# Token transpositions inside the last sub-chunk, weight pieces in another order, shares on GpSimd

## Chip, cores and metric

The program runs on all 8 cores of one Trainium2 chip. Each core computes 2 of the 16 batch items by itself; the cores exchange nothing. The metric is the device time in microseconds of the slowest core, the median of several executions.

## What is computed

A small vision tower of one layer: a state-space kernel makes the tokens `h`, then grouped attention with a causal mask and a mixture-of-experts step are added to them.

```
dtA = A * dt;  C' = C * (exp(dtA) - 1) / A;  V = exp(dtA[:, :, None] * ell)   # complex, 64 modes
h = 2 * Re(einsum('chn,hnl->chl', C', V))          # 16 x 192 tokens of 512
qkv = layernorm(h) @ weight_qkv.T                   # 4 groups: 4 q heads, one k, one v, D = 128
h = h + (softmax(mask(q k^T / sqrt(D))) v) @ weight_proj.T
f = layernorm(h); s = softmax(f @ router_weight.T + router_bias); w, i = top_k(s, 8)
h = h + f * sum(w) + einsum('tk,tkh->th', w, expert_bias[i])
```

## The kernel before

Every engine has its own program, written out by hand; the order within an engine is the order of the code, and semaphores join them. Nothing is scheduled by a planner.

**Sub-chunks.** The 192 tokens of an item are held as two halves of 96, and these are worked in 6 sub-chunks (`NSUB`). For each, ScalarE makes sines, VectorE multiplies tables (`tables`) and makes `cp_re` (`products`), GpSimd makes `cp_im` in `ssm_sub`: two products (L929, L931) and a subtraction (L932). TensorE multiplies both with tables (`ssm`, L462 and L464) and counts `cp_used`. ScalarE copies the result from PSUM (`store_sub`, L764); it is stored to DRAM and loaded back in another layout as tokens `H` (`load_tokens`, L415 and L420). The first two token tiles need sub-chunks 0 to 3, the third tile needs 4 and 5. The loads of the output weights (L431) stand behind the last load of `H` in SyncE's queue. Ahead of the last sub-chunk TensorE makes a Gram product of weights (L444).

**Split operands.** Matrices are held as two fp16 parts. ScalarE writes the high part of a result (`high_part`, L806), VectorE the low part (`low_part`, L1091). The weights are split in 11 pieces (`W_PIECES`), the high part by `high_weights` (L776) on ScalarE, the low part by `low_weights` (L1076) on VectorE. `SPLIT_AFTER` says behind which task's part a piece stands, on both engines. `w_split` counts weight rows that are ready.

**Tasks.** TensorE writes each task into one of 5 PSUM banks in turn (`RING`), and waits until the task 5 places earlier was evicted (`free`). The order is: transpositions of token tiles 0 and 1 (`xx`, L531), projections `A0` of the first two tiles (L540), values `V` 0, tile 2 (`XX` 2), `V` 1, projections `R0` of the third tile, and then four groups, each of: scores of both batch items (L523), projections for the next group, the output product of the group before (L606), transposition of the probabilities (`turn_probs`, L571), attention (L594 to L599).

**Moments and normalising.** VectorE takes moments of a tile (L1095 to L1097), GpSimd the inverse root (L936), VectorE normalises (L1100). Then VectorE scales the second weight set (`norm`, `scale`).

**Softmax.** VectorE masks and takes maxima (`mask_max`, L1112, L1116), ScalarE exponentials (L864), VectorE reciprocals (L1120), GpSimd the products with them (`normalise`, L942, L944, L945). In group 0 VectorE also squares output weights (L1070) between.

**The end.** For each of three tiles j: h2 (`add_tile`), moments, transposition (L685) and router logits (`logits`, L691), `route` (maximum, replacement of the top 8), ScalarE's exponential (`router_exps`, L877), `pick` (sum and weights of the top 8), TensorE turns the weights (`turn_weights`, L697), ScalarE copies them (L882), TensorE multiplies with the expert biases (`experts`, L704). `keep_busy` (L711) are products whose result nothing reads. Then the share of a tile (four small operations on `small`) scales h2 and the expert sum, and the output is stored.

## Time and profile before

| | before |
|---|---|
| median of 3 executions (185.32 to 185.84) | 185.73 us |
| the profiled execution, its own time | 182.93 us |
| its span, from the first to the last instruction | 180.9 us |
| TensorE busy in the span | 154.1 us (85%) |
| VectorE busy | 136.4 us (75%) |
| ScalarE busy | 114.7 us (63%) |
| GpSimd busy | 55.1 us (30%) |
| granted TensorE clock, mean (core 3) | 0.950 |

The profile is of core 3, the slowest of the eight; their spans are 179.9 to 180.9 us. Times in it count from the span's start. PE is TensorE, DVE VectorE, ACT ScalarE, POOL GpSimd, SP SyncE. A busy share is an average over stages that have different limits, so the rows further down are taken from single stages. Line numbers such as L1076 are those of the kernel before.

### The profile page before, as it was taken

How to read it: one execution, taken by the hardware profiler on the slowest of the kernel's cores; microseconds unless marked ns; L12 is line 12 of the kernel's file. 1: busy time of each engine (PE TensorE's matmuls, PEld its weight loads, DVE VectorE, ACT ScalarE, POOL GpSimd, SP SyncE). 2: the span in 40 equal slices, each digit the busy share in tenths (PEclk: the TensorE clock that was granted, in tenths of full speed). 3: DMA queues.
4: the chain of work that ended last, by engine and by line, in shares of the span. 5: the costliest groups of instructions: out<-in, count | busy, mean ns of one | idle time of the engine just before them, and what ended most of it. 6: DMA issues, size and time to landing. Idle time of an engine off the chain costs nothing.

```text
span 180.9 us, 3650 instructions; the slowest of 8 cores (179.9 to 180.9 us)
## 1 busy us (share of the span) xinstructions
PE 154.1 (85%) x1358; PEld 100.6 (56%) x1358; DVE 136.4 (75%) x389; ACT 114.7 (63%) x260; POOL 55.1 (30%) x72
## 2 busy tenths in 40 slices
PE   0068649975989998999999999999999999999980
PEld 0025447765978658656366546476555554546750
DVE  1999999999989767899899495476837292736853
ACT  3069895997952178799777965289906396711450
POOL 2530289999620100095000710003500007102340
PEclk9999955897899999999999999999999999999995
DMA  5999991124422699300000000000000000000013
GB/s 98 299 331 323 328 290 44 39 53 95 72 52 53 192 301 317 127 0 0 0 4 0 0 4 0 0 2 5 0 0 0 0 4 0 0 0 0 4 58 116
DMA packets 9569, 14.50 MB, mean 80 GB/s; under 512 B 6928, under 2 KB 7440, under 8 KB 8528
## 3 DMA queue, kind: packets, MB, share of 16 engines
q1 hardware_dynamic: 9296, 14.01, 26.4%
q10 hardware_dynamic: 256, 0.26, 0.5%
q8 instruction: 11, 0.18, 0.4%
q14 instruction: 6, 0.05, 0.1%
HBM read 12.70 MB, written 1.57 MB: 79 GB/s over the span
## 4 chain that ended last, share of the span: by engine, by line
PE 49%; DVE 29%; ACT 7%; issue 6%; POOL 5%; DMA 2%; DVEq 1%
PE four L540 14%; PE four L606 13%; PE four L523 7%; ACT P L864 5%; DVE w_arena L1076 3%; DVE phase L1013 2%; PE four L594 2%; POOL P L942 2%; DVE four L1024 2%; PE four L599 2%; POOL P L944 2%; DVE cp_re L1001 2%; PE four L598 2%; DVE cp_re L1027 2%; PE four L571 2%
## 5 line engine op out<-in xcount | busy, mean ns | idle before, releaser
L540 PE MATMUL four<-xT,w_arena 128*128 128x384 f16 (+2 forms) x300 | 40.1, 294 | 0.3 <-DVE xT L1091 0.3
L540 PEld LDWEIGHTS four<-xT,w_arena 128*128 128x128 f16 x300 | 26.9, 98 | 12.6 <-DVE xT L1091 0.4
L606 PE MATMUL four<-wp_arena,oT 128*128 128x512 f16 x144 | 32.4, 379 | 0.0
L942 POOL TENSOR_TENSOR P<-P,rec 128x512 f32<-128x512 f32 x8 | 9.2, 1150 | 73.6 <-DVE rec L1120 73.6
L864 ACT ACTIVATE P<-P,nmx,alpha 128x128 f32<-128x128 f32 (+1 forms) x48 | 23.8, 498 | 3.7 <-DVE nmx L1116 3.5
L606 PEld LDWEIGHTS four<-wp_arena,oT 128*128 128x128 f16 x144 | 14.0, 98 | 15.8
L462 PE MATMUL four<-cosine,cp_re 64*64 64x64 f32 x192 | 15.7, 262 | 3.4 <-POOL cp_im L932 3.4
L1076 DVE SCALAR_TENSOR_TENSOR w_arena<-w_arena,w_scale 128x1024 f16<-128x1024 f32 (+2 forms) x11 | 16.2, 1477 | 1.8 <-ACT w_arena L776 1.6
L462 PEld LDWEIGHTS four<-cosine,cp_re 64*64 64x64 f32 x192 | 13.8, 165 | 5.2 <-issue 2.5
L1091 DVE SCALAR_TENSOR_TENSOR PT<-four,PT 128x512 f16<-128x512 f32 (+1 forms) x16 | 8.9, 616 | 8.6 <-ACT PT L806 8.6
L464 PE MATMUL four<-phase,cp_im 64*64 64x64 f32 x192 | 15.4, 257 | 0.0
L806 ACT ACTIVATE PT<-four 128x512 f16<-128x512 f32 (+1 forms) x16 | 7.6, 546 | 11.3 <-PE four L571 11.3
L806 ACT ACTIVATE oT<-four 128x512 f16<-128x512 f32 (+1 forms) x16 | 7.6, 490 | 10.5 <-PE four L599 10.4
L1091 DVE SCALAR_TENSOR_TENSOR oT<-four,oT 128x512 f16<-128x512 f32 (+1 forms) x16 | 8.3, 550 | 7.9 <-ACT oT L806 7.8
L464 PEld LDWEIGHTS four<-phase,cp_im 64*64 64x64 f32 x192 | 14.1, 172 | 0.0
L776 ACT ACTIVATE w_arena<-w_arena,w_scale 128x1024 f16<-128x1024 f32 (+2 forms) x11 | 13.1, 1221 | 0.9 <-ACT S L764 0.9
L929 POOL TENSOR_TENSOR cp_u<-xc,phase 128x512 f32<-128x512 f32 x6 | 9.9, 1650 | 10.8 <-DVE phase L1013 10.3
L1112 DVE CUSTOM_DVE_ANT_0 P<-four,cst 128x128 f32<-128x128 f32 (+1 forms) x48 | 11.8, 308 | 0.2 <-PE four L523 0.2
L482 PE MATMUL four<-tab,turned_rates 32*128 32x384 bf16 x60 | 8.6, 447 | 3.2 <-DVE phase L1013 1.4
L806 ACT ACTIVATE qT<-four 128x256 f16<-128x256 f32 (+1 forms) x32 | 8.4, 324 | 4.5 <-PE four L540 4.5
L523 PE MATMUL four<-kT,qT 128*128 128x128 f16 (+1 forms) x144 | 10.3, 228 | 1.0 <-DVE qT L1091 0.6
L936 POOL TENSOR_TENSOR rstd<-rstd,cst 128x1 f32<-128x1 f32 x6 | 3.6, 592 | 24.8 <-DVE rstd L1097 24.8
(180 smaller groups left out, 309.4 us busy)
## 6 DMA issues: line engine op xcount, KB each, us to landing
wp_arena<-in_wp SPq DMA_DIRECT2D x4, 1024.0 KB, 11.5
w_arena<-in_wq SPq DMA_DIRECT2D x3, 1280.0 KB, 21.0
w_arena<-in_wq SPq DMA_DIRECT2D x1, 2304.0 KB, 13.8
ssm_out<-S SPq DMA_DIRECT2D x10, 64.0 KB, 1.8
H<-ssm_out SPq DMA_DIRECT2D x4, 128.0 KB, 3.5
out<-z SPq DMA_DIRECT2D x2, 256.0 KB, 2.0
tab<-in_phase_constants SPq DMA_DIRECT2D x1, 384.0 KB, 6.4
par<-in_par SPq DMA_DIRECT2D x1, 336.0 KB, 5.0
```

The source lines that it names most:

```text
L462: pe.matmul(o, pair_at(cp_re[rows, n % CP_SLOTS], s).rearrange("p q r -> p (q r)"), pair_at(cosine[rows, sub(n), A_LEN:], s), start=True, ...
L464: mm = pe.matmul(o, pair_at(cp_im[rows, n % CP_SLOTS], s).rearrange("p q r -> p (q r)"), pair_at(phase[rows, sub(n), A_LEN:], s), start=Fa ...
L523: mm = pe.matmul(b, lhs_of(i, l), rhs_of(i, r), start=(i == 0 and c == 0), stop=(last and i == n - 1 and c == 2))
L540: mm = pe.matmul(b[:, 0:cols.stop - cols.start], w_parts[:, row, l, k, :], xT[:, r, k, cols], start=(l + r + k == 0), stop=(r == 1 and k = ...
L606: mm = pe.matmul(acc[j][:, :], oT[:, l, h, j * P:(j + 1) * P], wp[:, g * QPG + h, r, :], start=(g == 0 and h == 0 and c == 0), stop=(g == ...
L776: act.activation(w_parts[:, r0:r1, 0], w_f32[:, r0:r1], ACT.Copy, scale=w_scale[:, 0:1] if r0 < ROWS0 else w_scale[:, 1:2]).then_inc(w_hi, 1)
L806: ins = act.activation(out_, in_of(of(task)), ACT.Copy, scale=scale)
L864: e = act.activation(t, t, ACT.Exp, bias=nmx[:, b2, i:i + 1], scale=alpha[:, min(g, 1):min(g, 1) + 1], accum_out=sums[:, b2, i:i + 1])
L942: pool.tensor_tensor(P0[:, b2], P0[:, b2], rec[:, b2, 0:QPG].unsqueeze(2).broadcast_to([P, QPG, S0]), ALU.mult)
L1076: dve.scalar_tensor_tensor(out=w_parts[:, r0:r1, 1], in0=w_f32[:, r0:r1], scalar=w_scale[:, 0:1] if r0 < ROWS0 else w_scale[:, 1:2], in1=w ...
L1091: ins = dve.scalar_tensor_tensor(out=to, in0=in_of(of(task)), scalar=s, in1=leading, op0=ALU.mult, op1=ALU.subtract)
L1112: ins = dve.tensor_tensor_reduce(o, s, m, 1.0, -3e38, ALU.add, ALU.max, mx[:, b2, c:c + 1])
```

## The change

It has four parts.

1. For the last sub-chunk GpSimd makes only the two products of `cp_im`; the subtraction is VectorE's, behind its last `products`. On VectorE the low weight pieces 0 and 1, which stood ahead of the token moments, stand behind them: piece 0 behind `norm(1)`, piece 1 behind the low parts of the two token tiles.
2. TensorE transposes token tiles 0 and 1 between the two halves of the last sub-chunk instead of behind it, and ScalarE evicts these transpositions ahead of the copy of the last sub-chunk.
3. Low weight piece 6 moves on VectorE from behind `V` 1 to between the masks of the two batch items in group 0; ScalarE keeps its place for the high part. TensorE's projections wait for their own weight row instead of all rows of the group.
4. At the end, shares are made tile by tile: those of tiles 0 and 1 on GpSimd, of tile 2 on VectorE, with tile 2's shift of h2 on GpSimd. The pick of tile 1 stands ahead of the routing of tile 2, the exponential of tile 1 ahead of the scaling of tile 0, and TensorE spreads four filler products between the turned weights and `experts`, where three stood in a row.

```diff
@@ tensor
                 ssm(n, range(BLK // 2))
                 if n + 3 < NSUB:
                     wrapped_phases(n + 3)
+                if n == NSUB - 1:
+                    xx(0)
+                    xx(1)
                 ssm(n, range(BLK // 2, BLK))
-            xx(0)
-            xx(1)
...
                 if g < NKV - 1:
-                    pe.wait_ge(w_split, row_end(g + 1))
                     for j in range(QPG + 1):
+                        pe.wait_ge(w_split, row_end(g) + j + 1)
                         project(("A", g + 1, j), row_end(g) + j, slice(0, PT))
...
             pe.wait_ge(free, len(TASKS))
-            keep_busy(3)
             turn_weights(1)
+            keep_busy(2)
+            experts(1)
+            keep_busy(1)
             turn_weights(2)
-            experts(1)
+            keep_busy(1)
             experts(2)
@@ scalar
             act.preload_act_table(ACT.Exp)
-            store_sub(5)
             for task in TASKS[0:2]:
                 high_part(task)
+            store_sub(5)
...
+                    if task == ("V", 1):
+                        high_weights(6)
...
             copy_h(2)
+            router_exps(1)
             scale_first_experts()
-            router_exps(1)
+            copy_weights(1)
             router_exps(2)
-            copy_weights(1)
             copy_weights(2)
@@ gpsimd
                 pool.wait_ge(cos_made, n + 1)
+                if n == NSUB - 1:
+                    pool.tensor_tensor(to, x_of(1, n, xc), a_of(cosine, n), ALU.mult).then_inc(last_im_parts, 1)
+                    return
...
+            own(share_of(0))
             root(1, f_var, f_rstd, TT - 1)
+            own(scale_and_shift(0))
+            share_of(1).then_inc(second_share, 1)
             pool.wait_ge(scaled, 1)
             pool.tensor_tensor(z[:, 0, :], z[:, 0, :], h2[:, 0, :], ALU.add).then_inc(first_made, 1)
+            pool.wait_ge(last_share, 1)
+            scale_and_shift(TT - 1).then_inc(last_added, 1)
@@ vector
                 products(n)
-            for n in range(2):
-                low_weights(n)
+            last_im = cp_im[:, (NSUB - 1) % CP_SLOTS]
+            dve.wait_ge(last_im_parts, 1)
+            dve.tensor_tensor(last_im, last_im, cp_u[:, :, :], ALU.subtract).then_inc(im_made, 1)
...
             norm(1)
+            low_weights(0)
             for task in TASKS[0:2]:
                 low_part(task)
+            low_weights(1)
             low_weights(2)
...
                 mask_max(g, 0)
+                if g == 0:
+                    low_weights(6)
                 mask_max(g, 1)
...
             route(1)
+            pick(1)
+            invert(1)
             route(2)
-            pick(1)
             pick(2)
-            share()
-            add_last_share()
+            invert(2)
+            share_last()
             finish(1)
             finish_last()
```

The new functions are these; `invert(j)` is the reciprocal of `small[:, 1]` of one tile.

```
def share_of(j):                                     # GpSimd
    s = [small[:, i, j:j + 1] for i in range(8)]
    pool.wait_ge(picked, j + 1)
    pool.wait_ge(inverted, j + 1)
    own(pool.tensor_tensor(s[5], s[4], s[3], ALU.mult))
    own(pool.tensor_tensor(s[5], s[5], rstd[:, 1, 1, j:j + 1], ALU.mult))
    pool.tensor_scalar(s[6], s[5], 1.0, None, ALU.add, ALU.bypass)
    return pool.tensor_scalar(s[7], mv[:, 1, j, 0:1], s[5], -1.0, ALU.mult, ALU.mult)

def scale_and_shift(j):                              # GpSimd
    return pool.tensor_scalar(h2[:, j, :], h2[:, j, :], small[:, 6, j:j + 1], small[:, 7, j:j + 1], ALU.mult, ALU.add)
```

Three places in the engines' order follow. Each row is a line of the program, the instruction, what it writes and reads, and in brackets the semaphores it waits for. The first is VectorE between the last `products` (writes `cp_re`) and the second weight scale; `w_arena` is a low weight piece, `stat` and `mv` are moments, `xn` the normalised tile, `xT` a tile's low part. Before:

```order
L1027 TENSOR_TENSOR cp_re<-cp_re,four 128x512 [waits dve1]
L1076 SCALAR_TENSOR_TENSOR w_arena<-w_arena,w_scale 128x2x512 [waits w_hi] x2
L1095 BN_STATS stat<-H 128x6 [waits h1_in,h0_in]
...
L1097 TENSOR_SCALAR rstd<-mv 128x1 [waits dve1]
L1100 TENSOR_SCALAR xn<-H,mv,rstd 128x512 [waits x_rstd] x2
L1037 TENSOR_REDUCE nrm<-four 128x1 [waits rows_squared,gram_full]
L1001 TENSOR_TENSOR nrm<-nrm,second_rows 128x1 [waits dve1]
L1042 TENSOR_SCALAR nrm<-nrm 128x1 [waits dve1]
L1091 SCALAR_TENSOR_TENSOR xT<-four,xT 128x4x128 [waits part_hi] x2
L1076 SCALAR_TENSOR_TENSOR w_arena<-w_arena,w_scale 128x512 [waits w_hi]
```

And in the change (its own line numbers):

```order
L1050 TENSOR_TENSOR cp_re<-cp_re,four 128x512 [waits dve1]
L1228 TENSOR_TENSOR cp_im<-cp_im,cp_u 128x512 [waits last_im_parts]
L1118 BN_STATS stat<-H 128x6 [waits h1_in,h0_in]
...
L1120 TENSOR_SCALAR rstd<-mv 128x1 [waits dve1]
L1123 TENSOR_SCALAR xn<-H,mv,rstd 128x512 [waits x_rstd] x2
L1060 TENSOR_REDUCE nrm<-four 128x1 [waits rows_squared,gram_full]
L1024 TENSOR_TENSOR nrm<-nrm,second_rows 128x1 [waits dve1]
L1065 TENSOR_SCALAR nrm<-nrm 128x1 [waits dve1]
L1099 SCALAR_TENSOR_TENSOR w_arena<-w_arena,w_scale 128x2x512 [waits w_hi]
L1114 SCALAR_TENSOR_TENSOR xT<-four,xT 128x4x128 [waits part_hi] x2
L1099 SCALAR_TENSOR_TENSOR w_arena<-w_arena,w_scale 128x2x512 [waits w_hi]
L1099 SCALAR_TENSOR_TENSOR w_arena<-w_arena,w_scale 128x512 [waits w_hi]
```

Two pieces went from ahead of the first moments to behind `nrm`, one ahead of and one behind the `xT` rows, and a subtraction (`cp_im`) came where they stood.

The second place is VectorE around the first masks of group 0. `128x3x512` is piece 6, `qT` and `kT` are the low parts of the third tile, `P,mx` the masks, `nmx` ends those of one batch item. Before:

```order
L1091 SCALAR_TENSOR_TENSOR V<-four,V 128x512 [waits part_hi]
L1076 SCALAR_TENSOR_TENSOR w_arena<-w_arena,w_scale 128x3x512 [waits w_hi]
L1091 SCALAR_TENSOR_TENSOR qT<-four,qT 128x2x64 [waits part_hi] x4
L1091 SCALAR_TENSOR_TENSOR kT<-four,kT 128x2x64 [waits part_hi]
L1112 ISA P,mx<-four,cst 128x128 [waits full]
...
L1116 TENSOR_SCALAR nmx<-mx,minus_alpha 128x6 [waits free]
L1112 ISA P,mx<-four,cst 128x128 [waits full]
```

And in the change:

```order
L1114 SCALAR_TENSOR_TENSOR V<-four,V 128x512 [waits part_hi]
L1114 SCALAR_TENSOR_TENSOR qT<-four,qT 128x2x64 [waits part_hi] x4
L1114 SCALAR_TENSOR_TENSOR kT<-four,kT 128x2x64 [waits part_hi]
L1135 ISA P,mx<-four,cst 128x128 [waits full]
...
L1139 TENSOR_SCALAR nmx<-mx,minus_alpha 128x6 [waits free]
L1099 SCALAR_TENSOR_TENSOR w_arena<-w_arena,w_scale 128x3x512 [waits w_hi]
L1135 ISA P,mx<-four,cst 128x128 [waits full]
```

Piece 6 stands behind the first `nmx`, and nothing is left between the low part of `V` and those of `qT`.

The third is TensorE behind the logits of tile 2. `lg` rows turn weights, `wT` rows are `experts`, `wp_arena` rows fillers. Before:

```order
L691 MATMUL four<-rw_centred,hT 128x64 [waits hT_ready]
L691 MATMUL four<-rw_centred,hT 128x64 x3
L711 MATMUL four<-wp_arena 128x512 [waits free]
L711 MATMUL four<-wp_arena 128x512 x2
L697 MATMUL four<-cst,lg 64x128 [waits picked] x2
L704 MATMUL four<-eb,wT 128x256 [waits wt_ready]
L704 MATMUL four<-eb,wT 128x256
L704 MATMUL four<-eb,wT 128x256 [waits wt_ready]
L704 MATMUL four<-eb,wT 128x256
```

And in the change:

```order
L694 MATMUL four<-rw_centred,hT 128x64 [waits hT_ready]
L694 MATMUL four<-rw_centred,hT 128x64 x3
L700 MATMUL four<-cst,lg 64x128 [waits picked,free]
L714 MATMUL four<-wp_arena 128x512 x2
L707 MATMUL four<-eb,wT 128x256 [waits wt_ready]
L707 MATMUL four<-eb,wT 128x256
L714 MATMUL four<-wp_arena 128x512
L700 MATMUL four<-cst,lg 64x128 [waits picked]
L714 MATMUL four<-wp_arena 128x512
```

Tile 1's turn and `experts` now stand ahead of tile 2's turn, with fillers between.

## Rows read from the trace of the kernel before

**Rows 1.** Busy time of each engine in one stretch; PEclk is the granted clock

```profile
95.00:143.40 48.40, 48.40 (x297) 27.50 (x295) 30.78 (x95) 30.20 (x89) 7.83 (x12) 1.00 0.00 1
```

**Rows 2.** Chain of work that ended last, around the token moments: start, us, what

```profile
45.79 2.15 DVE w_arena L1076 x2
47.94 1.27 issue
```

**Rows 3.** Load of sub-chunk 3's tokens into H: issue, time to landing

```profile
L415 SPq DMA_DIRECT2D H<-ssm_out x1: 316/316/316, 44.7 to 44.7; - x1
DMA to landing us min/median/max: 3.2/3.2/3.2
```

**Rows 4.** TensorE, the last sub-chunk's stretch and the second tile's transposition

```profile
49.25:51.35 2.10, 2.10 (x66) 1.00 0.29 67
...
52.81 0.66 PE L531 MATMUL four<-cst,xn 128*128 128x128 f32 x4 [0.34 <-DVE xn L1100]
```

**Rows 5.** Timelines of VectorE and TensorE: start, us, operation, [idle before, releaser]

```profile
68.87 1.82 DVE L1076 SCALAR_TENSOR_TENSOR w_arena<-w_arena,w_scale 128x1536 f16<-128x1536 f32 x1 [0.85 <-ACT w_arena L776]
...
71.04 2.20 PE L523 MATMUL four<-kT,qT 128*128 128x128 f16 x32 [0.60 <-DVE qT L1091]
```

**Rows 6.** Softmax of group 0 on VectorE, GpSimd, TensorE; last row the chain's, group 3

```profile
76.88 0.19 DVE L1120 RECIPROCAL rec<-sums 128x6 f32<-128x6 f32 x1 [0.43 <-ACT P L864]
...
81.94 1.60 POOL L944 TENSOR_TENSOR P<-P,rec 128x256 f32<-128x256 f32 x1
...
83.95 0.44 PE L571 MATMUL four<-cst,P 128*128 128x128 f32 x2 [0.19 <-POOL P L945]
...
153.39 0.57 POOL P L944
```

**Rows 7.** The end, on VectorE, ScalarE, TensorE and GpSimd, and one stretch of GpSimd

```profile
171.46 0.15 DVE L1277 TENSOR_SCALAR small<-top 128x1 f32<-128x1 f32 x1
...
172.27 0.31 ACT L877 ACTIVATE four<-lg,small 128x64 f32<-128x64 f32 x1
...
172.52 0.81 PE L711 MATMUL four<-wp_arena 128*128 128x512 f16 x3
174.33 0.30 PE L697 MATMUL four<-cst,lg 128*64 128x128 f32 x1 [0.19 <-DVE lg L1285]
...
174.62 1.07 PE four L704 x4
...
175.72 0.75 ACT L894 ACTIVATE four<-four,small 128x512 f32<-128x512 f32 x1 [0.79 <-PE four L704]
...
172.52 1.26 POOL L989 TENSOR_TENSOR z<-z,h 128x512 f32<-128x512 f32 x1
...
169.20:170.30 1.10, 0.87 (x4) 1.00 0.00 0
```

**Rows 8.** GpSimd's subtractions for sub-chunks 4 and 5

```profile
41.88 1.26 POOL L932 TENSOR_TENSOR cp_im<-cp_im,cp_u 128x512 f32<-128x512 f32 x1
...
46.06 2.15 POOL L932 TENSOR_TENSOR cp_im<-cp_im,cp_u 128x512 f32<-128x512 f32 x1
```

**Rows 9.** Output weight loads, their landing, and two places behind that need data

```profile
58.34 3.11 SPq L431 DMA_DIRECT2D wp_arena<-in_wp  x4
...
DMA to landing us min/median/max: 6.8/11.5/15.1
...
60.53 0.68 DVE L1095 BATCH_NORM_STATS2 stat<-H 128x6 f32<-128x512 f32 x1
...
68.98 1.07 ACT L792 ACTIVATE PT<-wp_arena 128x1024 f32<-128x1024 f32 x1
```

**Rows 10.** TensorE behind two waits in the sub-chunks, and the clock behind the second

```profile
39.10 0.34 PE L462 MATMUL four<-cosine,cp_re 64*64 64x64 f32 x4 [1.16 <-POOL cp_im L932]
...
43.28 0.47 PE L462 MATMUL four<-cosine,cp_re 64*64 64x64 f32 x4 [2.09 <-POOL cp_im L932]
...
43.50:46.50 3.00, 3.00 (x61) 3.00 (x60) 2.97 (x5) 3.00 (x4) 2.92 (x3) 0.50 0.60 108
```

More of the change, by code:

```diff
@@ L257, in vit_tower @@
         cp_used, s_made = sem("cp_used"), sem("s_made")
+        last_im_parts = sem("last_im_parts")
         gram_full, rows_squared, squares_full, norms, bounds, scales = (
@@ L267, in vit_tower @@
             sem(s) for s in ("h_turned", "hT_ready", "lg_full", "top_ready", "rest_ready", "all_exp"))
-        inverted, first_made = sem("inverted"), sem("first_made")
-        picked, shares, scaled, last_added, wt_full, wt_ready, eb_full, out_made = (
-            sem(s) for s in ("picked", "shares", "scaled", "last_added", "wt_full", "wt_ready", "eb_full", "out_made"))
+        inverted, first_made, second_share, last_share = (
+            sem(s) for s in ("inverted", "first_made", "second_share", "last_share"))
+        picked, scaled, last_added, wt_full, wt_ready, eb_full, out_made = (
+            sem(s) for s in ("picked", "scaled", "last_added", "wt_full", "wt_ready", "eb_full", "out_made"))
         block = ctx.enter_context(nc.Block())
@@ L366, in pieces @@
             return o_pieces(part, task[2]), OUT_EVAC
-        SPLIT_AFTER = {("V", 0): ("rows", 5), ("V", 1): ("rows", 6), ("T", 0, 3): ("rows", 7), ("V", 2): ("rows", 8),
+        SPLIT_AFTER = {("V", 0): ("rows", 5), ("T", 0, 3): ("rows", 7), ("V", 2): ("rows", 8),
                        ("A", 2, 1): ("rows", 9), ("A", 2, 2): ("rows", 10), ("A", 3, 1): ("output", 4), ("A", 3, 2): ("output", 5)}
@@ L892, in scale_second_experts @@
                 act.wait_ge(eb_full, 2)
-                act.wait_ge(shares, 1)
+                act.wait_ge(second_share, 1)
                 act.activation(acc[1][:, :], acc[1][:, :], ACT.Identity, scale=small[:, 3, 1:2],
@@ L979, in _ @@
                 root(1, f_var, f_rstd, j)
-            pool.wait_ge(picked, 1)
-            pool.wait_ge(inverted, 1)
-            own(pool.tensor_tensor(small[:, 5, 0:1], small[:, 4, 0:1], small[:, 3, 0:1], ALU.mult))
-            own(pool.tensor_tensor(small[:, 5, 0:1], small[:, 5, 0:1], rstd[:, 1, 1, 0:1], ALU.mult))
-            pool.tensor_scalar(small[:, 6, 0:1], small[:, 5, 0:1], 1.0, None, ALU.add, ALU.bypass)
-            own(pool.tensor_scalar(small[:, 7, 0:1], mv[:, 1, 0, 0:1], small[:, 5, 0:1], -1.0, ALU.mult, ALU.mult))
+            def share_of(j):
[9 more added lines that the diff above has]
+            own(share_of(0))
             root(1, f_var, f_rstd, TT - 1)
-            own(pool.tensor_scalar(h2[:, 0, :], h2[:, 0, :], small[:, 6, 0:1], small[:, 7, 0:1], ALU.mult, ALU.add))
+            own(scale_and_shift(0))
+            share_of(1).then_inc(second_share, 1)
             pool.wait_ge(scaled, 1)
             pool.tensor_tensor(z[:, 0, :], z[:, 0, :], h2[:, 0, :], ALU.add).then_inc(first_made, 1)
+            pool.wait_ge(last_share, 1)
+            scale_and_shift(TT - 1).then_inc(last_added, 1)
         @block.vector
@@ L1286, in pick, with invert, share_last @@
                                          op0=ALU.is_lt, op1=ALU.mult, accum_out=small[:, 4, j:j + 1]).then_inc(picked, 1)
-            def share():
-                s = [small[:, i, 1:TT] for i in range(8)]
-                dve.reciprocal(s[3], s[1])
+            def invert(j):
+                dve.reciprocal(small[:, 3, j:j + 1], small[:, 1, j:j + 1]).then_inc(inverted, 1)
+            def share_last():
+                s = [small[:, i, TT - 1:TT] for i in range(8)]
+                dve.wait_ge(inverted, TT)
                 dve.wait_ge(picked, TT)
-                tt(s[4], s[4], rstd[:, 1, 1, 1:TT], ALU.mult)
-                tt(s[5], s[4], s[3], ALU.mult)
+                stt(s[5], s[4], s[3], rstd[:, 1, 1, TT - 1:TT], ALU.mult, ALU.mult)
                 dve.tensor_scalar(s[6], s[5], 1.0, None, ALU.add, ALU.bypass)
-                dve.scalar_tensor_tensor(out=s[7], in0=mv[:, 1, 1:TT, 0], scalar=-1.0, in1=s[5],
-                                         op0=ALU.mult, op1=ALU.mult).then_inc(shares, 1)
-            def add_last_share():
-                j = TT - 1
-                dve.wait_ge(shares, 1)
-                dve.tensor_scalar(h2[:, j, :], h2[:, j, :], small[:, 6, j:j + 1], small[:, 7, j:j + 1],
-                                  ALU.mult, ALU.add).then_inc(last_added, 1)
+                dve.scalar_tensor_tensor(out=s[7], in0=mv[:, 1, TT - 1, 0:1], scalar=-1.0, in1=s[5],
+                                         op0=ALU.mult, op1=ALU.mult).then_inc(last_share, 1)
             def finish_last():
@@ L1325, in _ @@
             pick(0)
-            dve.reciprocal(small[:, 3, 0:1], small[:, 1, 0:1]).then_inc(inverted, 1)
+            invert(0)
             add_tile(2)
```

1 line of the change is left out of this document (added).

## The prediction

> **What bounds the kernel now.** I read the chain of work that ended last first, because it names the engine in turn, then the timelines of the single engines at the places the diff touches. Two kinds of stretch alternate. From 95.0 to 143.4 us TensorE is busy for 48.40 of 48.40 us [rows 1]: nothing in the diff shortens that, so any shift that arrives at 95 us is handed on to the end. The three edited places lie outside it, and each has another bound.
>
> Place one, 44 to 54 us. After its last product VectorE runs two low weight pieces, and only then the token moments. The chain has the two pieces from 45.79, then a stretch of 1.27 us from 47.94 before the moments at 49.21 [rows 2]. 47.94 is when the tokens are there: the last load of H was issued at 44.7 and landed 3.2 us later [rows 3]. So the tokens lie ready 1.2 to 1.3 us before VectorE looks at them. TensorE meanwhile does the last sub-chunk in the 2.1 us from 49.25, then waits for each normalised tile; the second transposition starts at 52.81 [rows 4].
>
> Place two, 66 to 84 us. TensorE's first scores at 71.04 had waited 0.60 us for low parts of qT that stood behind the 1.82 us low piece 6 on VectorE [rows 5]. Then softmax: masks, exponentials, reciprocals, GpSimd's products, and TensorE's second transposition of probabilities at 83.95 waits for GpSimd [rows 6]. The reciprocal of the first batch item at 76.88 had waited only 0.43 us for ScalarE; before that VectorE was busy throughout. VectorE with 0.43 us of slack, then GpSimd, bounds this stretch.
>
> Place three, the end. The chain goes: routing of tile 2, its exponential, the pick, two turned weight tiles, experts(1), ScalarE's scaling of acc[1] at 175.72, then the last sums and stores [rows 7].
>
> **The change, part by part.** The profiled execution took 182.93 us with a span of 180.9; its median is 185.73. I make the sum on the profiled one and carry the difference over unchanged.
>
> *The last cp_im.* GpSimd's subtraction took 2.15 us at 46.06, beside VectorE's low pieces, and 1.26 us one sub-chunk earlier [rows 8]. VectorE now does it; nearest row, its own 128x512 sums, 0.69 us. It ends near 46.8, long before the tokens at 47.94 and before TensorE, busy with sub-chunk 4 and a Gram product, reaches the last sub-chunk at 49.25. Earlier readiness buys nothing and the 0.69 us costs nothing; without the 1.2 us of idle VectorE it would cost 0.69. The Trainium skill ("GPSIMD Engine Reference", Specifications) says that GpSimd shares its SBUF interfaces with VectorE and contends with VectorE instructions that have two SBUF inputs. The trace agrees with 2.15 against 1.26 us. By that rule the removed overlap is real, but the sum is the same with or without it, as TensorE is the later one.
>
> *Tokens ahead of the pieces.* Moments start at about 48.0 instead of 49.21, so both normalised tiles and both transpositions come 1.2 us earlier, the second at 51.6. Bounds: 0 if the load lands later, 1.27 by the row. But half of the last sub-chunk now stands behind the transpositions: half of its 2.0 us (the 2.1 of [rows 4] less the drain of the last product), 1.0 us. Router sums and the first projection follow it. Net there: -1.2 + 1.0 = **-0.2 us**. Pieces 0 and 1 (1.28 us each alone) fit: piece 0 ends near 53.3 and the first projection starts near 54.1; piece 1 ends near 55.7 and the third projection starts near 56.8. What is late next is the third tile. VectorE took its moments at 60.53 [rows 9]; two pieces more are ahead of them (+2.4), everything starts 1.2 earlier, and I estimate 0.8 of its waits in that stretch as filled: 60.9, so the tile is ready at about 63.2 (62.8 before, by the same 0.4), just when TensorE turns to it. No margin, so little more than -0.2 can come through here.
>
> *The copy behind the transposition evictions.* The last sub-chunk ends 1.0 us after 52.1 instead of 51.3, so its copy, stores and loads are 1.85 us later. The output weights behind them go from 58.34 to 60.2; the first lands 6.8 us after issue, at 67.0, and ScalarE wants it at 68.98 [rows 9]. The last tokens land by 60.2, and VectorE's moments, 60.53 before, come near 60.9. Both are covered, by 1.9 and 0.7 us; uncovered, each microsecond would go straight through.
>
> *Low piece 6 behind the first masks.* Gain: the 0.60 us wait of the scores goes, as low parts follow ScalarE's copies at once. With -0.2 that makes the scores 0.8 us earlier. Loss: 1.74 us (1.82 less the overlap with its successor) now stand between the masks of the two batch items, ahead of the first reciprocal. Its slack of 0.43 us takes part of it. At the reciprocal: -0.8 + 1.74 - 0.43 = **+0.5 us**. GpSimd follows at once, so the second transposition comes at 84.45 instead of 83.95. Bounds: -0.8 if the reciprocal had slack for all of it (the 76.88 row excludes that), +0.9 without slack. From there every row to 95 us hangs on its predecessor, and the +0.5 goes on into the busy stretch. Per-row waits of the projections: piece 6 is done near 74.5 and wanted at 76.5, so nothing.
>
> *The end.* Tile 1's top value was ready at 171.61, but its exponential ran at 172.27, behind the scaling of acc[0] [rows 7]. Now it goes first, the pick is done at 172.4 (0.6 earlier than that exponential allows), and the weights of tile 1 are turned behind the logits at 172.5, where the fillers stood. Copy, then experts(1) at 173.2 for 1.06 us, one filler of 0.22, and tile 2's turn at 174.45 against 174.33 before. Its copy ends at 175.1, and the scaling of acc[1] follows there instead of at 175.72: **-0.6 us**. GpSimd's queue behind it: shares of tile 1 from 172.5 to 173.6 (four small rows in 1.1 us for tile 0), its sum of 1.26 us until 174.85, then the last shift, for which I take the same 1.26 as the upper bound: done by 176.1, and VectorE wants it at 176.6. Cover 0.5 us or more. Bounds: 0 if GpSimd or the turn of tile 2 is late, -0.9 if the fillers cost nothing.
>
> Sum: +0.5 - 0.6 = **-0.1 us**, 182.8 for the profiled execution, 185.6 on the median. Less than 0.3% (0.56 us) cannot be told from no change.
>
> **The rivals.**
> 1. *Cheaper middle, faster.* GpSimd's 128x256 product took 1.60 us at 81.94 beside a VectorE square, and 0.57 us in the last group [rows 6]. If the shift parts the two, up to 1.0 us goes and the +0.5 becomes -0.5: 185.73 - 0.5 - 0.6 = 184.6. Against it: squares and reciprocals move together, so their overlap should stay. By the page cited above the pair contends only while both run, which would give this time only if they part.
> 2. *The clock falls, slower.* TensorE finishes its first transposition of probabilities 0.8 us earlier and gets the second 0.5 us later: 1.5 us idle instead of the 0.19 at 83.95 [rows 6]. The gap of 2.09 us before 43.28 was followed by a granted clock of 0.50 (1.2 GHz), in which four products took 0.47 us; behind a gap of 1.16 us they took 0.34 [rows 10]. Behind the long gap the slow stretch lasted some 3 us (to the last rows of that sub-chunk, near 46.5); the same here loses 1.5: 185.6 + 1.5 = 187.1. It decides from gaps between those two. For it: 1.5 lies between. Against: the projections ahead of it are dense, the small products ahead of 41.2 are not. The Trainium skill ("TensorE: Matmul & The Clock Gate", Part 1) has the throttled state as the default that activity releases; the 0.50 behind the long gap agrees.
> 3. *GpSimd late at the end.* Were its last shift 1.1 us later than I have it, 0.6 beyond the cover, the -0.6 would go: 185.73 + 0.5 = 186.2. For it: six operations in series, five of them new there. Against: the cover.
> 4. *Tokens not ready.* If the last load lands near 49.2, the first edit yields only the +1.0 of the split sub-chunk, in place of -0.2: 185.6 + 1.2 = 186.8. Against it: the landing row.
>
> **How the numbers follow.** Forecast 0.46 (own range 185.2 to 186.0), rival 1 0.18, rival 2 0.10, rival 3 0.12, rival 4 0.08, others 0.06. Faster: rival 1, a fifth of the forecast's case (a tail of -0.9 with a middle of +0.3), half of the rest, 0.30. Slower: rivals 2 and 4, about half of 3, a little of the forecast and half of the rest, 0.28. Same: 0.42. The range, 184.6 to 187.0, reaches to rivals 1, 3 and 4 and just short of 2.
>
> **What would show it.** The moments start near 48.0 and the first projection within 0.3 us ahead of its old 54.34. The first scores start with no wait; the first reciprocal comes near 77.4 straight behind a square; the second transposition of probabilities comes near 84.45 with about 1.5 us of idle TensorE ahead, at full clock. Between the scores' start and that transposition 12.9 us become about 14.2. The scaling of acc[1] follows the fillers' old place (172.52) after 2.6 us instead of 3.2. I am wrong if the middle shift is negative, if the clock row shows 0.5 behind 84 us, or if the last sum waits for GpSimd.

## The result, and the profile after

The changed kernel takes **185.93 us** in the median of 20 executions (lowest 185.11); the kernel before, run in turn with it, 185.68 (lowest 182.47). The ratio of comparable executions is **1.0144, 95% interval 1.0107 to 1.0181**: slower, where I had forecast no measurable change. Some executions, whatever the kernel (4 of these 20), have cores of one die or both at a clock of 0.80 to 0.87 and spans of some 200 us; they are left out of everything that follows, which leaves 16 of the changed kernel, with a median of 185.78 us. The ratio compares these 16 with chiefly the quicker executions of before, so it is much larger than the distance of the medians. Of the 20 executions of before 5 took 182.5 to 182.8 us, and all others over 185.1; of the 16 of after none is below 185.1. What the change has done is to take away the quick executions: a typical one is only 0.1 to 0.4 us slower (185.78 against 185.68 here, and against 185.40 over all executions of before). So the first thing to explain is why there are two groups at all; the prediction never asked.

The spans by core of the profiled execution (185.48 us) answer half of it:

```profile
core 0: 180.2 us, clock 0.960
core 1: 183.2 us, clock 0.957
core 2: 181.8 us, clock 0.960
core 3: 179.6 us, clock 0.970
core 4: 180.3 us, clock 0.988
core 5: 183.3 us, clock 0.958
core 6: 179.5 us, clock 0.953
core 7: 179.9 us, clock 0.976
```

Five cores lie near 180 us, two 3 us above, one (core 2) between. The kernel's time is that of its slowest core, so one such core in eight sets it. Below I call a core *long* if its span is above 181.2 us. Over all 63 executions of before that were made for the comparisons 93 of 504 core spans are long (18%), all of them above 182.3 us. Of after 38 of 128 are long (30%), 29 of them above 182.3.

Busy time by stretches, first core 0, then core 1 of the changed kernel. Columns: stretch, us, then PE, PEld, DVE, ACT, POOL busy, granted clock, DMA share, GB/s:

```profile
43.00:46.50 3.50, 3.50 (x61) 3.38 (x58) 2.62 (x5) 3.48 (x5) 2.09 (x2) 0.52 0.51 88
46.50:48.00 1.50, 1.50 (x30) 1.50 (x28) 0.71 (x2) 1.46 (x3) 0.00 (x0) 1.00 0.04 6
48.00:51.00 3.00, 2.31 (x44) 1.83 (x42) 2.45 (x8) 1.26 (x2) 1.36 (x2) 1.00 0.23 52
51.00:54.00 3.00, 3.00 (x49) 2.74 (x50) 2.93 (x7) 1.94 (x4) 0.00 (x0) 1.00 0.27 44
54.00:57.00 3.00, 3.00 (x30) 2.68 (x29) 2.86 (x8) 0.77 (x2) 0.00 (x0) 1.00 0.19 44
```

```profile
43.00:46.50 3.50, 3.50 (x91) 3.43 (x86) 2.80 (x5) 3.48 (x5) 2.25 (x2) 1.00 0.53 94
46.50:48.00 1.50, 1.50 (x42) 1.40 (x39) 0.73 (x2) 1.46 (x3) 0.00 (x0) 1.00 0.09 15
48.00:51.00 3.00, 0.99 (x12) 0.62 (x7) 2.44 (x8) 1.43 (x2) 1.35 (x2) 1.00 0.19 46
51.00:54.00 3.00, 3.00 (x39) 2.71 (x39) 2.94 (x6) 1.24 (x3) 0.00 (x0) 0.56 0.27 44
54.00:57.00 3.00, 3.00 (x17) 2.56 (x17) 2.79 (x8) 0.68 (x2) 0.00 (x0) 0.50 0.19 44
```

Read the clock column downwards. Core 0 runs at half clock (0.52, 1.2 GHz for most of the stretch) at 43 to 46.5 us and is back at full clock behind. Core 1 goes the other way: full clock (61 against 91 matmuls in the first stretch), so it is ahead; then TensorE is busy for only 0.99 of 3.00 us; then it falls to 0.50 and does 17 products in the 3 us in which core 0 does 30. I call cores of the first kind *late*, of the second *early*. What core 1's TensorE did in between:

```profile
47.85 0.33 PE L466 MATMUL four<-phase,cp_im 64*64 64x64 f32 x4
49.85 0.66 PE L533 MATMUL four<-cst,xn 128*128 128x128 f32 x4 [1.67 <-DVE xn L1123]
50.84 0.67 PE L533 MATMUL four<-cst,xn 128*128 128x128 f32 x4 [0.34 <-DVE xn L1123]
...
53.40 1.97 PE L647 MATMUL four<-rw,cst 128*128 128x64 f32 x8
...
55.55 2.72 PE L542 MATMUL four<-xT,w_arena 128*128 128x256 f16 x12
```

It waits 1.67 us for the first normalised tile at the place to which the change moved the transpositions. On core 0 that wait is 0.35 us, the router's sums take 1.10 us, and the first projection starts at 53.72. On core 1 the sums take 1.97, the projection starts at 55.55, and the first scores at 72.76, 3.1 us behind core 0's.

The rest of core 0, which answers to [rows 5], [rows 6] and [rows 7]: VectorE, GpSimd and TensorE in the softmax of group 0, then the end.

```profile
75.58 1.22 DVE L1093 SCALAR_TENSOR_TENSOR oT<-wp_arena 128x1024 f32<-128x1024 f32 x1
...
76.83 0.19 DVE L1143 RECIPROCAL rec<-sums 128x6 f32<-128x6 f32 x1
...
81.90 1.60 POOL L954 TENSOR_TENSOR P<-P,rec 128x256 f32<-128x256 f32 x1
...
69.66 2.69 PE L525 MATMUL four<-kT,qT 128*128 128x128 f16 x36
...
81.94 0.60 PE L573 MATMUL four<-cst,P 128*128 128x128 f32 x4
83.91 0.66 PE L573 MATMUL four<-cst,P 128*128 128x128 f32 x4 [1.37 <-POOL P L955]
```

```profile
174.94 0.73 ACT L901 ACTIVATE four<-four,small 128x512 f32<-128x512 f32 x1
...
172.65 0.59 PE L714 MATMUL four<-wp_arena 128*128 128x512 f16 x2
173.17 1.13 PE L707 MATMUL four<-eb,wT 64*128 64x256 f32 x4
...
174.46 0.27 PE L700 MATMUL four<-cst,lg 128*64 128x128 f32 x1
...
175.26 0.77 POOL L1003 TENSOR_SCALAR h<-h,small 128x512 f32<-128x512 f32 x1 [0.38 <-DVE small L1327]
```

The scores start without a wait, the second transposition of probabilities waits 1.37 us, and the scaling of acc[1] runs straight behind the turned weights of tile 2.

**The span, split at three events.** For the five cores of after that did not fall, and the eight of the profiled execution before, none of which fell:

| stretch | before | after | forecast |
|---|---|---|---|
| start of the first projection (median) | 53.79 | 53.49 (-0.30) | -0.2 |
| from there to the second transposition of probabilities | 29.61 | 30.19 (+0.58) | +0.7 |
| from there to the end of the span (core 0) | 97.07 | 96.29 (-0.78) | -0.6 |
| sum | | -0.50 | -0.1 |

The second and third rows hold within 0.1 us on every core that is counted. The first is less certain: in a second profile of before (next section) the median start is 53.47 on the cores that did not fall, so the gain there is 0.3 us or nothing, and the sum lies between -0.5 and -0.2. Over all executions the core spans that are not long have the same median in both kernels, 180.2 us. So cores that don't fall did about what was forecast. What makes the kernel slower is the fall in the others; a part of the time that lies outside the span adds to it (last section).

### The profile page after: what moved, and what is told of

It is laid out like the page before. It is cut to its first block, busy times and chain, and to the rows that moved or that the text cites. A ratio compares the mean times of both kernels' runs of the same rounds, so it can differ in the third digit from the quotient of the medians.

```text
span 183.2 us, 3671 instructions; the slowest of 8 cores (179.5 to 183.3 us)
## 1 busy us (share of the span) xinstructions
PE 156.2 (85%) x1359; PEld 101.8 (56%) x1359; DVE 136.3 (74%) x389; ACT 114.7 (63%) x260; POOL 54.5 (30%) x76
## 4 chain that ended last, share of the span: by engine, by line
PE 52%; DVE 23%; POOL 10%; ACT 6%; DMA 4%; issue 3%; DVEq 0%; ACTq 0%; POOLq 0%
PE four L542 17%; PE four L608 13%; PE four L525 6%; ACT P L871 3%; DVE w_arena L1099 3%; DVE P L1135 2%; PE four L596 2%; POOL P L952 2%; PE four L601 2%; POOL P L954 2%; PE four L600 2%; POOL cp_u L936 2%; PE four L573 2%; DMA H<-ssm_out 2%; PE four L694 1%
## 5 line engine op out<-in xcount | busy, mean ns | idle before, releaser
L542 PE MATMUL four<-xT,w_arena 128*128 128x384 f16 (+2 forms) x300 | 41.4, 300 | 0.3 <-DVE xT L1114 0.3
L542 PEld LDWEIGHTS four<-xT,w_arena 128*128 128x128 f16 x300 | 27.6, 101 | 13.2 <-DVE xT L1114 0.4
L464 PE MATMUL four<-cosine,cp_re 64*64 64x64 f32 x192 | 14.8, 253 | 4.1 <-POOL cp_im L942 4.1
L464 PEld LDWEIGHTS four<-cosine,cp_re 64*64 64x64 f32 x192 | 12.9, 156 | 6.0 <-issue 3.6
L1099 DVE SCALAR_TENSOR_TENSOR w_arena<-w_arena,w_scale 128x1024 f16<-128x1024 f32 (+2 forms) x11 | 15.1, 1384 | 1.0 <-ACT w_arena L781 1.0
L466 PE MATMUL four<-phase,cp_im 64*64 64x64 f32 x192 | 14.4, 245 | 0.0
L1114 DVE SCALAR_TENSOR_TENSOR qT<-four,qT 128x256 f16<-128x256 f32 (+1 forms) x32 | 9.7, 349 | 4.8 <-ACT qT L811 4.7
L466 PEld LDWEIGHTS four<-phase,cp_im 64*64 64x64 f32 x192 | 13.0, 161 | 0.0
```

Source lines behind the costliest of these rows:

```text
L464: pe.matmul(o, pair_at(cp_re[rows, n % CP_SLOTS], s).rearrange("p q r -> p (q r)"), pair_at(cosine[rows, sub(n), A_LEN:], s), start=True, ...
L466: mm = pe.matmul(o, pair_at(cp_im[rows, n % CP_SLOTS], s).rearrange("p q r -> p (q r)"), pair_at(phase[rows, sub(n), A_LEN:], s), start=Fa ...
L542: mm = pe.matmul(b[:, 0:cols.stop - cols.start], w_parts[:, row, l, k, :], xT[:, r, k, cols], start=(l + r + k == 0), stop=(r == 1 and k = ...
L1099: dve.scalar_tensor_tensor(out=w_parts[:, r0:r1, 1], in0=w_f32[:, r0:r1], scalar=w_scale[:, 0:1] if r0 < ROWS0 else w_scale[:, 1:2], in1=w ...
L1114: ins = dve.scalar_tensor_tensor(out=to, in0=in_of(of(task)), scalar=s, in1=leading, op0=ALU.mult, op1=ALU.subtract)
```

## Experiments

Two theories. **Clock:** TensorE's idle ahead of the token transpositions lets the granted clock fall, in cores that come there early. **Order:** the moved work itself costs (half a sub-chunk behind the transpositions). "Long" counts core spans above 181.2 us. For before the median is 185.40 us and 93 of 504 are long, for the changed kernel 185.78 us and 38 of 128.

**Before again.** The kernel before, unchanged.

> The kernel before, unchanged, to see how often one of its cores is 3 us longer than the others. Clock theory (TensorE's idle time ahead of the token transpositions lets its clock fall to 0.50 behind them, in some cores of some executions, and this costs 2.5 to 4 us there): some executions have all eight spans below 181.5 us and others one or more cores at 182.5 to 184, at most 1 core in 6, always with the 0.50 stretch somewhere between 50 and 60 us. Order theory (the loss is in the moved work itself): all spans of before within 1 us, and 0.50 only near 43 to 47 us. Time against before: ratio 1.000 within 0.005 by both.

Measured: 185.42 (6 executions), ratio 1.0109 (0.998 to 1.024), although nothing was changed: a kernel with two groups differs from itself by this much in six executions. Its profiled execution (185.82 us) had one long core, core 2 with 183.8 us:

```profile
43.00:46.50 3.50, 3.50 (x93) 3.43 (x90) 3.47 (x5) 3.50 (x4) 3.42 (x3) 1.00 0.51 94
...
48.00:51.00 3.00, 1.97 (x64) 1.83 (x63) 2.86 (x8) 2.25 (x3) 0.66 (x2) 1.00 0.21 49
51.00:54.00 3.00, 2.33 (x14) 2.10 (x14) 2.06 (x7) 1.40 (x3) 0.68 (x1) 0.77 0.45 90
54.00:57.00 3.00, 3.00 (x16) 2.44 (x16) 2.86 (x8) 0.00 (x0) 0.00 (x0) 0.50 0.25 42
```

Its waits on TensorE in that stretch:

```profile
47.87 0.34 PE L462 MATMUL four<-cosine,cp_re 64*64 64x64 f32 x4 [0.57 <-POOL cp_im L932]
...
51.33 0.66 PE L531 MATMUL four<-cst,xn 128*128 128x128 f32 x4 [1.36 <-DVE xn L1100]
52.32 0.88 PE L531 MATMUL four<-cst,xn 128*128 128x128 f32 x4 [0.34 <-DVE xn L1100]
```

The same fall, in the kernel before, and in the upper group: an early core idles 0.57 us for GpSimd's cp_im in the last sub-chunk and 1.36 and 0.34 us for the normalised tokens. Cores 1, 6 and 7 were early as well, with the same waits, and did not fall. All 52 of the 63 executions of before that have a long core took over 184.9 us. The upper group of before is thus the same fall, seen in one profile and in the spans of the rest.

**Tokens behind.** The transpositions go back behind the whole last sub-chunk; all else as changed.

```
                 if n == NSUB - 1:
-                    xx(0)
-                    xx(1)
                 ssm(n, range(BLK // 2, BLK))
+            xx(0)
+            xx(1)
```

> The change with the two token transpositions put back behind the whole last sub-chunk; all else as changed. Clock theory: in the cores that reach the last sub-chunk early, TensorE has 1.0 us more work ahead of its wait, the wait shrinks from 1.3 to 1.9 us to 0.3 to 0.9, and the clock falls in fewer cores (under 1 in 10 instead of 1 in 4); in the other cores the first projection starts within 0.4 us of where it does in the change, since the sub-chunk no longer stands behind the transpositions. Median execution 1.5 to 2.5 us below the change. Order theory: the same share of cores above 182.5, median within 0.5 us of the change.

Measured: 183.03 (12 executions), 4 of 96 long; ratio 0.9999 (0.993 to 1.007), now against the quick group of before. Four early cores wait 0.7 to 1.2 us for the tokens, and none falls. The median drops by 2.75 us against the changed kernel.

Not all of this is the clock. The expectation had the first projection of the late cores within 0.4 us of the changed kernel's; it starts 1.1 us earlier on cores of either kind (median 52.42 against 53.49). That is the half sub-chunk behind the transpositions, which the prediction had at +1.0. Half of it reaches the end: cores that are not long have a median span of 179.65 us over all executions, against 180.2. So the order costs 0.5 us, and the missing falls are the rest.

**Fill the gap.** 24 products into an unused bank ahead of the moved transpositions.

```
                 if n == NSUB - 1:
+                    for w in row_blocks(row_end(1), row_end(1) + 6):
+                        pe.matmul(bank[3][:, 0:P], w, w, start=True, stop=True)
                     xx(0)
```

> The change with 24 products of 128x128 on weight bits, read by nobody, ahead of the two token transpositions: about 1.4 us of TensorE work. Clock theory: where TensorE waited 1.3 to 1.9 us the wait shrinks to under 0.5 and the clock no longer falls, no core above 182; where it waited 0.35 us the fillers push the transpositions about 1.0 us later. Slowest core near 181 to 182, median 2 us or more below the change. Order theory: 0.5 to 1.0 us slower than the change in all cores, and the share of cores above 182.5 is unchanged.

Measured: 183.70 (6 executions), 8 of 48 long, but none above 182.0 and no fall in the profiled one. Its early cores wait 0.65 us at most for both tiles of tokens together. The one with the longest wait, core 7:

```profile
48.00:51.00 3.00, 2.35 (x30) 1.90 (x27) 2.42 (x9) 1.16 (x2) 1.36 (x2) 1.00 0.23 52
51.00:54.00 3.00, 3.00 (x50) 2.75 (x49) 3.00 (x5) 1.77 (x3) 0.00 (x0) 1.00 0.24 38
54.00:57.00 3.00, 3.00 (x30) 2.68 (x29) 2.86 (x8) 0.77 (x2) 0.00 (x0) 1.00 0.23 53
```

This is the cleanest test: the order of work is that of the changed kernel, only the idle is filled, and 2.1 us of its median are gone, although work was added. Late cores pay for the 24 products (they take 1.39 us, from 47.84 to 49.23 on core 0, an early one): their first projections start at 53.9 to 54.6 us.

**Piece 6 back** (its halves where they were before).

> The change with low piece 6 (and its high part's place) as before, behind the low part of V 1. Both theories: from the start of the first scores to the second transposition of probabilities 12.9 us instead of 14.25, the scores 0.6 us later, so this transposition about 0.6 to 0.7 us earlier relative to the first projection. Clock theory: the same share of cores with the 0.50 stretch behind 50 us as in the change (about 1 in 4), so the median gains only the 0.6. Order theory: the gain is the larger part of the loss, 1.5 us or more.

Measured: 184.76 (11 executions), 20 of 88 long; two of four early cores fell, behind waits of 2.4 and 2.8 us. On all eight cores the stretch from projection to second transposition is 29.6 us again, the same as before, so piece 6 costs +0.58 us net where I had +0.7. The median gained 1.0 us, more than the 0.6 that the clock theory had.

**The wait without the work.** The transpositions stand behind the last sub-chunk, and only the wait for their tokens is left between its halves.

```
                 if n == NSUB - 1:
-                    xx(0)
-                    xx(1)
+                    pe.wait_ge(xn_ready, 2)
                 ssm(n, range(BLK // 2, BLK))
+            xx(0)
+            xx(1)
```

> The changed kernel with the two token transpositions behind the whole last sub-chunk, but with the wait for both centred tokens left between its halves, so the idle of TensorE is kept and no work is moved. Clock theory (the idle itself lets the granted clock fall behind it): as in the changed kernel, one core span in five above 182.3 us, median 185.3 to 186.0, falls to 0.50 behind 51 us in cores that were at full clock at 43 to 46.6 us. Order theory (the loss lies in the moved transpositions, their bank and the copies behind them): like the kernel with the transpositions behind and no wait, median about 183.0, at most one core span in twenty above 182.3.

> The kernel that keeps the wait between the halves and moves no work, again, since few executions of its first look can be compared. Clock theory: undisturbed executions at 184.5 to 186.2 us, long cores in one span in five. Order theory: 183.

Measured over both: 184.41 to 186.75 (5 of 10 executions can be used, median 185.68), 18 of 40 long, 14 of them above the 182.3 us of the expectation. In the profile of the second, three of its five early cores fell, behind waits of 2.3 to 2.9 us, and none of three late ones. An early core, then a late one:

```profile
43.00:46.50 3.50, 3.50 (x87) 3.43 (x83) 2.58 (x5) 3.48 (x5) 2.04 (x2) 1.00 0.53 87
...
48.00:51.00 3.00, 0.19 (x6) 0.19 (x8) 2.42 (x9) 0.77 (x1) 1.36 (x2) 1.00 0.26 57
51.00:54.00 3.00, 3.00 (x42) 2.88 (x39) 1.71 (x4) 0.60 (x1) 0.00 (x0) 0.63 0.21 33
54.00:57.00 3.00, 3.00 (x17) 2.65 (x16) 2.84 (x4) 1.77 (x3) 0.00 (x0) 0.50 0.09 20
```

```profile
43.00:46.50 3.50, 3.50 (x71) 3.38 (x67) 2.93 (x5) 3.26 (x4) 2.37 (x2) 0.61 0.58 104
...
48.00:51.00 3.00, 1.82 (x45) 1.57 (x42) 2.41 (x8) 1.60 (x2) 1.36 (x2) 1.00 0.22 52
51.00:54.00 3.00, 2.81 (x48) 2.74 (x48) 2.23 (x6) 0.98 (x2) 0.00 (x0) 1.00 0.27 44
```

Same program, same order of work; the idle differs (2.9 and 1.4 us), and only the first core falls. Two other early cores idled 2.1 and 2.5 us and did not.

With the sequence on TensorE of "tokens behind" (183.03) the wait alone gives 2.65 us back. But that is not the price of the fall alone, as the wait also delays every core: the five that did not fall start their first projection at 54.29 us (median) against 52.42 and have spans of 181.0 against 179.4. So up to 1.6 us are the wait itself, and some of the long cores just above 181.2 come from it. What shows the fall here is the clock column. Together with "fill the gap" it puts the order theory out as the cause of the long cores; the 0.5 us of order above remain.

**Before with the DVE subtraction alone.** GpSimd's last subtraction goes to VectorE, ahead of the two low pieces, which stay ahead of the tokens; nothing else is changed.

> The kernel before with one part of the change alone: DVE subtracts the last imaginary product, the rest stands as before, the two first weight pieces are still made ahead of the tokens. In the kernel before, a core at full clock at 43 to 46.6 us waits about 2.1 us for that product in the middle of the last sub-chunk and 1.4 us for the centred tokens behind it. If only the first of these idles makes the clock fall, no core falls here and the median is 182.5 to 183.3 us. If any idle of TensorE between 46 and 52 us does it, the waits now lie together ahead of the token transpositions (2.5 to 3.5 us), a core span in five or more is above 182.3 us and the median stays at 185.2 to 186.0.

> The kernel before with the DVE subtraction alone, again, for the same reason. In its first look every core that had waited 1.8 us or more for centred tokens fell to 0.50 behind 51 us (5 of 8) and no other. If that holds, undisturbed executions lie at 185.2 to 186.2 us, with a third or more of the core spans above 182.3, more than in the kernel before (15 in 100).

Measured over both: 185.27 to 185.81 (5 of 11 executions can be used, median 185.41), 21 of 40 long, the largest share of all. The expectation puts the wait for cp_im in the middle of the last sub-chunk at 2.1 us; that one stands a sub-chunk earlier, at the 2.09 of [rows 10], and the one meant here is the 0.57 us shown above. It is gone, and in its place every early core idles 1.79 us ahead of the first transposition instead of 1.36; the expectation had 2.5 to 3.5. The idle of the stretch has not grown in sum (2.13 us with the second tile's wait, 2.27 before), but its longest piece has. In the first profiled execution all five early cores fell; in the second two of four, with the same idle. Its cores 5 and 6:

```profile
50.58 0.66 PE L532 MATMUL four<-cst,xn 128*128 128x128 f32 x4 [1.79 <-DVE xn L1104]
```

```profile
50.55 0.66 PE L532 MATMUL four<-cst,xn 128*128 128x128 f32 x4 [1.79 <-DVE xn L1104]
```

Core 5 stays at 1.00, core 6 has 0.65 at 51 to 54 us and 0.50 behind. So the fall is a chance for each core, not a switch. The Trainium skill ("TensorE: Matmul & The Clock Gate", Part 1) says of a kernel's start that the number of matmuls at the low clock differs from run to run of the same kernel, by how the start happens to lie to a monitor of activity that runs free. The two cores agree with that, in the middle of a kernel; no trace here shows the monitor itself.

**Both undone.** Transpositions behind, piece 6 back; VectorE's subtraction, tokens ahead of pieces and the tail kept.

> The changed kernel with two of its parts undone: the first two token transpositions stand behind the whole last sub-chunk, and low piece 6 is made where it was before. The DVE subtraction of the last imaginary product, the tokens ahead of the pieces and the whole tail are kept. If the two losses are independent (the clock that falls behind the idle ahead of the token transpositions; 0.6 us of the span from the wait of the second transposition of probabilities), they add: cores without a long span at 179.0 to 179.4 us against 180.2 in the kernel before, at most one core span in ten above 182.3, median 182.0 to 182.8 us, ratio of like executions 0.993 to 0.998. If piece 6 costs only in executions whose TensorE is early anyway, the median stays at the 183.0 us of the kernel with the transpositions alone moved back.

> The kernel with the transpositions behind the last sub-chunk and piece 6 back, unchanged, for more executions of it: the first look gave 182.21 us beside 185.43 of the kernel before, and no core above 182.3 us in 48. If the idle ahead of the token transpositions (0.7 to 1.1 us there, in cores at full clock at 43 to 46.6 us) is too short to let the clock fall, again no long core in at least 40 spans and a median of 181.9 to 182.6 us. If the first look was luck, long cores as often as in the kernel before (15 in 100) and a median above 184.

Measured: **182.21 and 182.43** (6 and 12 executions; before in turn with them 185.43 and 185.41), 6 of 144 long. The intervals of the ratio, 0.981 to 1.008 and 0.992 to 1.006, set it against the quick group of before; in the medians it gains 3.0 to 3.2 us, as 12 of its 18 executions have no long core. Nine early cores in two profiled executions waited 0.3 to 1.2 us, none fell. One with the longest wait:

```profile
48.00:51.00 3.00, 1.81 (x42) 1.44 (x37) 2.42 (x8) 1.39 (x2) 1.36 (x2) 1.00 0.21 50
51.00:54.00 3.00, 2.70 (x23) 2.27 (x24) 2.93 (x7) 1.98 (x4) 0.00 (x0) 1.00 0.25 40
```

The expectation's "no long core" was too strong: 3 of the 96 spans of the second run are above 182.3 us. None of these was profiled, so what happened in them is open. Cores that are not long have a median span of 179.3 us, against 180.2 before.

**The same with the old tail.**

> The same kernel as the one with the transpositions behind and piece 6 back, but with the whole tail as before (one share for the two last tiles, all three ahead of the last shift, experts and fillers in the old order). The prediction gave the tail 0.6 us. If it is so, this one is 0.4 to 0.8 us slower than the other, in its median and in the median span of its cores without a long one (179.6 to 180.0 us). If GpSimd's shift or the second tile's activation took the gain back, the two agree within 0.2 us.

Measured: 182.92 (4 executions), 0 of 32 long. Two cores that reach the second transposition of probabilities at the same 83.13 us (core 7 here, core 0 of "both undone") end at 180.1 and 179.4: the tail is worth **0.7 us**; by the medians of the times it is 0.5. The cores' median span is 180.15 us, just above the 179.6 to 180.0 expected, and so level with before (180.2). VectorE's subtraction, the tokens ahead of the pieces and the transpositions' evictions ahead of the last copy are what this kernel keeps of the change; they thus shorten no core that does not fall. What they bring is that cores hardly fall: 0 of 32 against 93 of 504.

**The router's sums in the gap.** "Both undone", with the eight products of the sums ahead of the transpositions.

> The same kernel with the eight products of the router's sums (1.0 us of TensorE) ahead of the two token transpositions, where early cores wait 0.7 to 1.1 us for the centred tokens, in place of behind them. If TensorE's idle there is on the path, early cores gain up to the wait, 0.5 to 1.0 us, and late ones (half clock at 43 to 46.6 us, no wait there) neither gain nor lose; the time is that of the slowest core, so the median falls by 0 to 0.6 us. If the path of the early cores goes through DVE's tokens, their copies and first weight pieces anyway, nothing moves: within 0.2 us.

Measured: 182.69 (11 executions), 0 of 88 long; ratio 0.9953 (0.990 to 1.001). Against 182.39 over both runs of "both undone" nothing is gained. The reason is a wait that takes the place of the other:

```profile
49.98 1.06 PE L533 MATMUL four<-cst,xn 128*128 128x128 f32 x8
...
52.20 1.05 PE L542 MATMUL four<-xT,w_arena 128*128 128x256 f16 x8 [0.85 <-DVE w_arena L1096]
```

VectorE, with the tokens and then piece 0, bounds that place, as the second theory there said.

**All profiled cores together.** 13 profiled executions, of both kernels and all variants, hold 104 cores. Late (clock under 0.95 at 43 to 46.5 us): 50, none of which fell at 51 to 57 us. Early: 54. Of 25 early cores that waited 1.2 us or less for the two tiles of tokens together none fell; of 29 that waited 1.6 us or more, 16 did.

## Why the prediction was wrong

- **The step that failed** is "Tokens ahead of the pieces", where I made the sum "Net there: -1.2 + 1.0 = -0.2 us". For cores that don't fall it was about right: the start of the first projection moved by -0.30 or by nothing, according to which profile of before is taken, and "tokens behind" shows the +1.0 as 1.1. What the step left out is the granted clock at that place, to which it gave no term although [rows 10] show a fall behind a wait. And I read one core, a late one: [rows 10] show its clock at 0.50 up to 46.5, and so its TensorE came to the transpositions when the tokens were nearly there. Early cores end the first half of the last sub-chunk 1.3 us sooner (48.18 on core 1, 49.52 on core 0). The change takes the wait for cp_im and half a sub-chunk out of their way, and the longest idle, 1.36 us before, becomes 1.33 to 1.94: the three with the longest fell, against one of six early cores in the two profiled executions of before. A fall here costs a core 3.3 us (1.9 up to the first projection, the rest behind it); core 2, which was back at full clock sooner, lost only the 1.9.
- **The scale was wrong too.** "I make the sum on the profiled one and carry the difference over unchanged": the 2.8 us between 182.93 and 185.73 were this very fall, already in the kernel before. The profiled execution was one of the minority without it. A difference can't be carried over a gap that nobody has explained.
- **The clock rival stood at the wrong place.** The mechanism of rival 2 is what happened, but 30 us earlier and at 3.3 us a core where I had 1.5. At its own place TensorE idled 1.37 us (1.5 forecast) on all eight cores, and the clock stayed at 1.00.
- *The last cp_im* at nothing: right for itself (VectorE's 0.69 us at 45.12, behind it 1.44 us of idle for the tokens' load), wrong in "earlier readiness buys nothing": alone it raised the long cores from 18% to 21 of 40. The prediction also read the 1.27 us behind 47.94 [rows 2] too simply: in the timeline of before VectorE is busy from 45.79 to the moments, as the second piece takes 2.30 us there, beside GpSimd's subtraction, where the first takes 1.28.
- *Piece 6*: scores without a wait; from the scores to the second transposition 12.91 became 14.25 us (forecast 14.2); the reciprocal follows 7.17 us behind the scores, as forecast (77.4 - 70.2), and that straight behind a square. Right.
- *The end*: -0.78 by the split and 0.7 by experiment, against -0.6. The last shift on GpSimd waits for VectorE's share and takes 0.77 us, not the bound of 1.26, so rival 3 had no ground. Rival 1 failed at the 1.60 us of GpSimd's 128x256 product, which is unchanged; rival 4 at the moments, which start at 47.26 when the load lands.

With the fall left out, the path measured -0.5 to -0.2 against -0.1 forecast, and about 0.3 is given back outside the span (last section). With it, every one of the 16 executions of the changed kernel has a long core, where 11 of 63 of the kernel before had none.

## What to carry over

Where a kernel's executions fall into two groups, find out first what separates them, core by core: read the clock and the waits at the edited place on every core, the early and the late ones, before a sum is made on any. Two short idles of TensorE that become one longer one can cost more than both; here the cores that were ahead became the last ones. And an edit that makes an engine ready sooner (the subtraction on VectorE) needs the next wait in line shortened with it: alone it made the largest share of long cores, together with the tokens ahead of the pieces it is part of the best variant.

## What the runs showed of the hardware

- Of 50 cores that were at half clock at 43 to 46.5 us none fell at 51 us. 47 of them come late to the next waits and idle there for 0.5 us or less at a time, which may be all the reason. But in "the wait without the work" three of them idled 1.4 to 1.5 us and did not fall either, and no run separates the shorter idle from the half clock before it. It costs them little: in the profiled execution of before again the late cores have spans of 179.8 to 180.5 us, the early ones that didn't fall 180.1. Why half of the cores are at half clock there, behind the same wait, is open.
- Time minus the longest span is 1.8 to 2.1 us in the executions of the kernel before (median 1.9), and 2.1 to 2.3 in the changed one (2.2) and in the other variants, even in the one that only moves one subtraction and adds one semaphore (2.11 to 2.17 us). These 0.2 to 0.3 us lie outside the first-to-last instruction, are as large as what the path gained, and weren't in my sum at all. No run separates their cause.
